# The experts' down bias moved from one seed per token tile into the expert blocks

### What does this kernel compute?

```python
probs = probs * mask                                   # top 2 of 8
probs = probs / (probs.sum(axis=-1, keepdims=True) + 1e-09)
g = jnp.einsum('nd,edf->nef', xf, gate_w) + gate_b
u = jnp.einsum('nd,edf->nef', xf, up_w) + up_b
h = jax.nn.silu(g) * u
expert_out = jnp.einsum('nef,efd->ned', h, down_w) + down_b
y = jnp.einsum('ne,ned->nd', probs, expert_out)
...
x = x + ffn(layernorm(x))                              # second residual
```

### What does the change do?

The eight bias rows are no longer loaded at the start; each block loads its expert's row, broadcast to 128 partitions, into one of two buffers. VectorE scales the buffer by the gates before it waits for the down projection, and the scaling of the block's rows becomes a multiply-add. The gates' transpose, the seed matmul, and the `y0` add are gone; `x2` itself is stored as the first output. TensorE waits for `slots_ready` where it waited for `y0_ready`.

```diff
-            sp.dma_start(bd_r[:, :], down_b).then_inc(self_in, 16)
...
             def store_y0(t, signal):
-                sp.wait_ge(y0_ready, t + 1)
-                sp.dma_start(out[bass.ds(t * P, P), :], y0[:, :]).then_inc(signal, 16)
+                sp.wait_ge(var2_ready, t + 1)
+                sp.dma_start(out[bass.ds(t * P, P), :], x2[:, :]).then_inc(signal, 16)
...
+            def load_down_bias(n, e):
+
+                if n >= 2:
+                    sp.wait_ge(y_ready, n - 1)
+                sp.dma_start(bd_b[n % 2][:, :], down_b[bass.ds(e, 1), :].squeeze(0).partition_broadcast(P)
+                             ).then_inc(down_bias_in[n % 2], 16)
...
                 load_ids(n)
                 if n == NSTAGE[2]:
                     store_y0(TA + 1, last_y0_stored)
-                load_bias(n)
+                e_last, e = e, load_bias(n)
+                load_down_bias(n - 1, e_last)
+            load_down_bias(NB - 1, e)
...
-                    free, count = ((y0_ready, t - 2), (o1_evac, 2 * (t - 1)), (var2_ready, t - 1),
+                    free, count = ((slots_ready, t - 2), (o1_evac, 2 * (t - 1)), (var2_ready, t - 1),
...
-                mm(aside[:, 0:E], ones_sq[:, :], chosen_sum[:, :], start=False, stop=True)
-                nc.tensor.transpose(aside[0:E, P:2 * P], gates[:, :], ident[:, :]).then_inc(rank_ps, 1)
-
-            def close_seed(t):
-
-                aside = place(t)
-                pe.wait_ge(gT_ready, t - 1)
-                mm(aside[:, 0:D], gatesT[:, :], bd_r[:, :], start=True, stop=True).then_inc(seed_ps, 1)
+                mm(aside[:, 0:E], ones_sq[:, :], chosen_sum[:, :], start=False, stop=True
+                   ).then_inc(rank_ps, 1)
...
             def block_weigh(n):
 
+                dve.wait_ge(ids_in[n % 3], 16 * (n // 3 + 1))
+                dve.wait_ge(down_bias_in[n % 2], 16 * (n // 2 + 1))
+                w.tensor_scalar(bd_b[n % 2][:, :], bd_b[n % 2][:, :], ids[:, n, 1:2], None, ALU.mult
+                                ).then_inc(down_bias_ready, 1)
+                dve.wait_ge(down_bias_ready, n + 1)
                 dve.wait_ge(down_ps, n + 1)
-                dve.wait_ge(ids_in[n % 3], 16 * (n // 3 + 1))
                 if n >= 2:
                     dve.wait_ge(rows_added, 16 * (n - 1))
-                w.tensor_scalar(y_rows[n % 2], bank[4][:, 0:D], ids[:, n, 1:2], None, ALU.mult).then_inc(y_ready, 1)
+                w.scalar_tensor_tensor(y_rows[n % 2], bank[4][:, 0:D], ids[:, n, 1:2], bd_b[n % 2][:, :],
+                                       ALU.mult, ALU.add).then_inc(y_ready, 1)
...
             def close_rank(t, aside):
                 dve.wait_ge(rank_ps, t - 1)
                 step(w.tensor_tensor(pos[:, :], aside[:, 0:E], region[:, :], ALU.add))
-                w.tensor_copy(gatesT[:, :], aside[0:E, P:2 * P]).then_inc(gT_ready, 1)
...
-            def close_y0(t, aside):
-
-                dve.wait_ge(seed_ps, t - 1)
-...
-                w.tensor_tensor(y0[:, :], aside[:, 0:D], x2[:, :], ALU.add).then_inc(y0_ready, 1)
```

More of the change, by code:

```diff
@@ L119, in perceiver_program @@
         bu_c = sb("bu_c", [P, E, FT])
-        bd_r = sb("bd_r", [E, D])
         biasT = sb("biasT", [P, 2, E * FT])
@@ L247, in perceiver_program @@
         gate_hit = sb("gate_hit", [P, TOPK, E])
-        gatesT = sb("gatesT", [E, P])
         before = sb("before", [P, P])
@@ L261, in perceiver_program @@
         xgT = zeros[:, :].rearrange("p (c k) -> p c k", c=DC)
-        y0 = sb("y0", [P, D])
+        bd_b = [sb(f"bd_b{i}", [P, D]) for i in range(2)]
         up_to = sb("up_to", [P, E, E])
@@ L325, in perceiver_program @@
             sem(n) for n in ("var2_ready", "rstd2_ready", "xn2_ready", "x2T_ps", "x2T_evac", "lg_ps", "lg_evac"))
-        lg_centred, lg_exp, chosen_ready, gates_ready, rank_ps, gT_ready, slots_ready, seed_ps, y0_ready = (
-            sem(n) for n in ("lg_centred", "lg_exp", "chosen_ready", "gates_ready", "rank_ps", "gT_ready",
-                             "slots_ready", "seed_ps", "y0_ready"))
+        lg_centred, lg_exp, chosen_ready, gates_ready, rank_ps, slots_ready = (
+            sem(n) for n in ("lg_centred", "lg_exp", "chosen_ready", "gates_ready", "rank_ps", "slots_ready"))
+        down_bias_in, down_bias_ready = [sem(f"down_bias_in{i}") for i in range(2)], sem("down_bias_ready")
         q1_bd_half_ready = sem("q1_bd_half_ready")
@@ L411, in body @@
                         store_xn2(s - 3, xn2_stored)
-                if not fixed or s >= 3:
-                    store_y0(s - 3, y0_stored)
+                        store_y0(s - 3, y0_stored)
             def load_ids(n):
@@ L429, in load_bias @@
                              ).then_inc(bias_in[n % 2], 16)
+                return e
+            def load_down_bias(n, e):
[3 more added lines that the diff above has]
+                             ).then_inc(down_bias_in[n % 2], 16)
             body(1)
@@ L458, in _ @@
             load_ids(0)
-            load_bias(0)
+            load_down_bias(0, load_bias(0))
             load_ids(1)
-            load_bias(1)
+            load_down_bias(1, load_bias(1))
             load_ids(2)
+            store_y0(TA - 1, y0_stored)
             sp.wait_ge(v_ps, B)
@@ L466, in _ @@
             load_expert(E - 1, 2, late_in[2])
-            store_y0(TA - 1, y0_stored)
-            load_bias(2)
+            e = load_bias(2)
             sp.wait_ge(slots_stored, 16 * TOPK * TA)
@@ L473, in _ @@
             load_ids(4)
-            load_bias(3)
+            e_last, e = e, load_bias(3)
+            load_down_bias(2, e_last)
+            store_y0(TA, last_y0_stored)
             store_xn2(TA, last_xn2_stored)
-            load_bias(4)
-            store_y0(TA, last_y0_stored)
+            e_last, e = e, load_bias(4)
+            load_down_bias(3, e_last)
             sp.wait_ge(last_slots_stored, 16 * TOPK)
@@ L482, in _ @@
             load_ids(6)
-            load_bias(5)
+            e_last, e = e, load_bias(5)
+            load_down_bias(4, e_last)
             store_xn2(TA + 1, last_xn2_stored)
-            load_bias(6)
+            e_last, e = e, load_bias(6)
+            load_down_bias(5, e_last)
             sp.wait_ge(last_slots_stored, 16 * TOPK * 2)
@@ L919, in close_weigh @@
                 elif not first(t, 2):
-                    pe.wait_ge(y0_ready, t - 2)
+                    pe.wait_ge(slots_ready, t - 2)
                 pe.wait_ge(attT_ready, t - 1)
@@ L955, in close_rank @@
                 pe.wait_ge(chosen_ready, t - 1)
-                pe.wait_ge(gates_ready, t - 1)
                 if not first(t, 2):
@@ L988, in attend_qk @@
                 if first(t, 1):
-                    pe.wait_ge(self_in, 16 * 8)
+                    pe.wait_ge(self_in, 16 * 7)
                 pe.wait_ge(x1T_evac, t)
@@ L1070, in body @@
                         close_weigh(t)
-                    if j == 3 and close and not is_last(t):
-                        close_seed(t)
             tile_loop(pe, step, 0, body)
@@ L1082, in _ @@
             block_gate(0, w)
-            close_seed(T - 1)
             turn(T - 1, BT - 1, 1)
             pe.wait_ge(late_in[1], 16)
-            pe.wait_ge(y0_ready, TA)
+            pe.wait_ge(slots_ready, TA)
             block_up(0, w)
@@ L1125, in _ @@
             block_down(2, w_last)
-            close_seed(T)
             w_last, w = w, block_weights(4)
@@ L1146, in _ @@
             block_up(5, w)
-            close_seed(T + 1)
             w_last, w = w, block_weights(6)
@@ L1400, in prepare_self @@
                 w.tensor_scalar(sbo_s[:, :], sbo_b[:, :], one_m_dw[:, 0:1], None, ALU.mult)
-                dve.wait_ge(self_in, 16 * 8)
+                dve.wait_ge(self_in, 16 * 7)
                 w.transpose(biasT[:, 0, :], bg_c[:, :, :].rearrange("p e f -> p (e f)"))
@@ L1556, in close_x2 @@
                 dve.wait_ge(rms_ready, t - 1)
+                if isinstance(t, int) and t == T + 1:
+                    dve.wait_ge(last_y0_stored, 16)
+                elif not (isinstance(t, int) and t <= 2):
+                    dve.wait_ge(y0_stored, 16 * (t - 2))
                 step(w.scalar_tensor_tensor(x2[:, :], aside[:, 0:D], rms[:, 0:1], x1b[:, :], ALU.mult, ALU.add))
@@ L1696, in body @@
                         attend_x1(t, x1b)
-                    if j == 3 and close and not is_last(t):
-                        close_y0(t, aside)
                     if j == 3 and attend:
@@ L1723, in _ @@
             invert_sums(B, 1)
-            close_y0(T - 1, bank[1])
             close_sums(T)
@@ L1764, in _ @@
             close_slots(T)
-            close_y0(T, bank[2])
             close_turn(T + 1)
@@ L1789, in _ @@
             block_up(5)
-            close_y0(T + 1, bank[7])
             block_hidden(5)
```

### Where does the old version spend its time?

One profiled execution on the slowest core, in us unless ns is written; L12 is line 12 of the kernel. 1 busy time (PEld: TensorE's weight loads), 2 busy tenths in 40 slices (PEclk: granted clock), 3 DMA queues, 4 the chain that ended last, 5 costly groups with the idle time before them and its releaser, 6 DMA issues.

```text
span 502.3 us, 11370 instructions
## 1 busy us (share of the span) xinstructions
PE 462.2 (92%) x3582; PEld 315.1 (63%) x3582; DVE 294.4 (59%) x1041; ACT 203.7 (41%) x569; POOL 185.5 (37%) x288
## 2 busy tenths in 40 slices
PE   7899999999899899999999999798777999999991
PEld 6457766677677677677677666365453555555551
DVE  4453444667667667667667787878845444444440
ACT  1255554653653654654654645324131222222220
POOL 4111123343343343343343326344532434434422
PEclk9799999999999999999999999999768999999997
DMA  8601814111711511511511016123143555555531
GB/s 262 200 23 46 274 43 141 49 35 34 163 35 34 160 36 34 157 39 33 159 38 31 21 35 200 54 74 65 25 124 74 127 125 127 126 125 127 125 74 21
DMA packets 37233, 46.15 MB, mean 92 GB/s; under 512 B 7896, under 2 KB 29408, under 8 KB 37200
## 3 DMA queue, kind: packets, MB, share of 16 engines
q1 hardware_dynamic: 31936, 39.55, 26.2%
q0 software_dynamic: 4928, 6.05, 7.5%
q10 hardware_dynamic: 336, 0.14, 0.2%
HBM read 39.78 MB, written 6.03 MB: 91 GB/s over the span
## 4 chain that ended last, share of the span: by engine, by line
PE 70%; DVE 12%; issue 8%; POOL 4%; DMA 3%; ACT 1%; POOLq 1%; SPq 0%; DVEq 0%
PE bank L730 10%; PE bank L744 9%; PE bank L882 8%; PE bank L910 7%; PE bank L891 7%; PE bank L811 6%; PE bank L826 4%; PE bank L994 2%; PE bank L844 2%; PE bank L787 2%; DVE attT_bd L1548 2%; PE bank L901 2%; PE bank L984 1%; PE bank L933 1%; PE bank L1022 1%
## 5 line engine op out<-in xcount | busy, mean ns | idle before, releaser
L1416 DVE CUSTOM_DVE_ANT_0 work<-bank,mask_add 128x257 f32<-128x257 f32 x128 | 49.5, 423 | 65.7 <-PE bank L811 65.1
L1268 ACT ACTIVATE work<-work,s_min 128x257 f32<-128x257 f32 x128 | 64.1, 502 | 40.3 <-DVE s_min L1416 40.3
L730 PE MATMUL bank<-arena,wk 128*128 128x256 f32 x256 | 63.8, 392 | 0.5 <-DMA arena<-in_ctxT 0.5
L744 PE MATMUL bank<-wv,arena 128*128 128x256 f32 x256 | 60.6, 379 | 0.1
L581 POOL DMA_INDIRECT out<-work,ids x23 | 36.8, 1598 | 51.5 <-DVE work L1534 45.6
L744 PEld LDWEIGHTS bank<-wv,arena 128*128 128x128 f32 x256 | 48.6, 190 | 7.1 <-DMA wv<-in_wvT 0.5
L730 PEld LDWEIGHTS bank<-arena,wk 128*128 128x128 f32 x256 | 46.0, 189 | 10.6 <-issue 3.9
L910 PE MATMUL bank<-arena,work 128*128 x184 | 47.5, 404 | 2.3 <-ACT work L1199 2.3
L882 PE MATMUL bank<-arena,zeros 128*128 x92 | 46.6, 630 | 2.0 <-issue 0.3
L910 PEld LDWEIGHTS bank<-arena,work 128*128 128x128 f32 x184 | 36.7, 202 | 15.7 <-issue 11.4
L560 POOL TENSOR_TENSOR spread<-same_query,p_inv 128x128 f32<-128x128 f32 x32 | 12.8, 399 | 85.0 <-DVE p_inv L1425 84.8
(11 more groups left out here) (227 smaller groups left out, 805.0 us busy)
## 6 DMA issues: line engine op xcount, KB each, us to landing
qT<-expert_bias SPq DMA_DIRECT2D x23, 512.0 KB, 4.0
arena<-in_ctxT SPq DMA_DIRECT2D x32, 256.0 KB, 2.8
arena<-in_gate_w SPq DMA_DIRECT2D x8, 512.0 KB, 4.2
arena<-in_up_w SPq DMA_DIRECT2D x8, 512.0 KB, 5.7
arena<-in_down_w SPq DMA_DIRECT2D x8, 512.0 KB, 8.1
x_all<-in_x SPq DMA_DIRECT2D x2, 512.0 KB, 6.9
expert_x<-xn SPq DMA_DIRECT2D x8, 128.0 KB, 1.7
out<-y SPq DMA_DIRECT2D x8, 128.0 KB, 1.7
```

Source lines behind the costliest of these rows:

```text
L730: ins = mm(bank[0][:, oc * KM:(oc + 1) * KM], wk[:, c, oc * P:(oc + 1) * P], ctx_b[j][:, c, :], start=(c == 0), stop=(c == DC - 1))
L744: ins = mm(bank[1][:, kt * D:(kt + 1) * D], ctx_b[j][:, c, kt * P:(kt + 1) * P], wv[:, c, :], start=(c == 0), stop=(c == DC - 1))
L1268: a.activation(p_exp[i][:, g, :], s_m[g][:, :], ACT.Exp, bias=s_min[:, g:g + 1], scale=-1.0, accum_out=p_sum[i][:, g:g + 1]).then_inc(exp_ ...
L1416: w.tensor_tensor_reduce(out=s_m[g][:, :], in0=bank[2 + g % 2][:, 0:K], in1=mask_add[:, :], scale=1.0, scalar=BIG, op0=ALU.add, op1=ALU.mi ...
```

### What were the times without the change?

| quantity | value |
|---|---|
| time, median of 3 (lowest to highest) | 504.35 us (501.99 to 504.4) |
| profiled execution: own time, span | 504.1 us, 502.3 us |
| mean granted TensorE clock | 0.97 |
| busy: TensorE, VectorE, ScalarE, GpSimd | 462.2, 294.4, 203.7, 185.5 us |
| 60 to 335 us (main loop, first blocks): TensorE, VectorE busy | 264.14, 189.19 of 275 us |
| 335 to 400 us (last two tiles beside blocks 1 to 8) | 53.77, 39.53 of 65 us |
| 400 to 502 us (blocks alone): TensorE, VectorE busy, DMA share | 90.66, 38.63 of 102 us, 0.48 |
| gate and up bias of a block, 512 KB broadcast, issue to landing | 4.0 us |
| longest waits of TensorE: on `h_rows` before turn | 7.9 us, 3 times |

### What happened to the run time?

Slower: a run takes 0.68% more time than it did.

| | before | after |
|---|---|---|
| time, median of 20 runs (lowest to highest) | 503.11 us (501.58 to 504.4) | 506.28 us (503.61 to 508.88) |
| profiled execution: own time, span | 504.1, 502.3 us | 505.95, 504.0 us |
| TensorE, VectorE busy | 462.2, 294.4 us | 460.2, 297.1 us |
| mean granted TensorE clock | 0.97 | 0.964 |

The ratio is 1.0068, 95% interval 1.0055 to 1.0081: the change costs 0.7%, or 3.2 us by the medians. TensorE lost 2.0 us of work and the kernel became slower.

What follows compares the result with a forecast made beforehand. TensorE was taken to bound the kernel where work goes away; 4.6 us from the main loop plus 0.5 us from the last two tiles: 504.35 - 5.1, about 499.3 us. Predicted 499.5 us, between 496.8 and 502.8 us.

Steps and rivals of the forecast that it cites:

- Six tiles give 6 x (0.62 + 0.15), about 4.6 us: Main loop, six tiles closed before the last two: each loses a 0.62 us seed and a 0.15 us transpose.
- I count that stage as 0.5 us gained: Last two tiles: dropped add, copy and seed, less 0.4 us scalings in blocks 0 to 2, gain 0.5 us.
- The blocks alone stay as they are: Long run of blocks: TensorE sets the 6.19 us period, the scaling falls into VectorE's idle time, so no change.
- The way in which it could become slower: Blocks: loads delay scatters; at 1.7 us, 17 blocks lose 0.4 us each, about 506 us; slower over 0.5%: chance 0.09.

### Why was the prediction wrong?

The forecast was 499.5 us, faster; the kernel took 506.28 us against 503.11 us, slower by 0.68% (0.55 to 0.81%). Two costs ate more than the gain: one exchanged wait, the largest loss in the traces (4.0 us), and the new work for the bias in the blocks. The change without either gained 0.42%, 2.1 us; the wait costs 0.49%, 2.5 us, and loads and scalings of the bias cost 0.61%, 3.1 us.

The wait: TensorE used to wait for `y0_ready` before it wrote bank 1 again; the change put `slots_ready` there. Inside the main loop the two are as good as each other: TensorE has no idle time ahead of the v projection, which waits for them, before or after (0.0 us in all from 60 to 310 us). In the hand-over to the blocks VectorE signals the old one before, and the new one after, an exponential of ScalarE and the slots of the tile. The up projection of block 0 then sat idle for 4.92 us and ran at the low clock, 3.77 instead of 1.98 us. With only this wait exchanged for one on the bank's last reader, the changed kernel took 504.8 us, level with before (ratio 0.9997 to 1.0041). The kernel before with only this wait added took 508.06 us, 0.9% slower. By the same sums the change with the wait and without the work for the bias would be level with before too (-0.42 + 0.49%), but no run has that kernel.

Step by step:

- **"Six tiles give 6 x (0.62 + 0.15), about 4.6 us" of the main loop: the mechanism was right, the size was not.** By the trace the loop gave 0.41 us per closed tile, and the stretch from the key projection of batch 1 to the gate projection of block 0 gave 2.1 us at best (282.57 to 280.49 us). The 0.62 us of the seed were read from the chain, but 0.22 us of idle time at the loop's jump had been hidden behind it, and the transpose, estimated at 0.15 us, was worth under 0.05 us. Only five of the six seeds lie ahead of the first gate projection. In five of the six profiles without the seed the clock also fell once at the end of the loop and took 1.6 us, so that 0.5 us of those 2.1 were left. With all seeds gone and nothing put in their place, in a kernel without down bias and without the new wait, the time fell by 0.42% (0.14 to 0.7%), or 2.1 us. That is the whole gain that was there, against 5.1 us in the forecast.
- **"I count that stage as 0.5 us gained", of the last tiles beside the first blocks: this step failed, and with it the sign.** It added up instructions and never asked where the new signal comes in VectorE's order, in the hand-over from the loop to the blocks: the exchanged wait appears nowhere in the forecast. It also put the scalings at 0.4 us for each of blocks 0 to 2, 1.2 us, and gave the loads no term in its sum, where both together cost 3.1 us. From the gate projection of block 0 to the one of block 7, 78.6 us became 84.6 us. 4.0 us of that is the exchanged wait. About 0.4 us is the scaling of the bias for blocks 1 and 2 on VectorE's chain (0.8 us: that stretch takes 17.46 us with the scalings, 16.65 us with only the loads) less the saved add and copy (17.04 us before). Another 0.4 us stands ahead of the transpose of block 5, and 0.5 us less ahead of the last tile's self-attention scores, where the kernel before with only the wait added is 0.5 us shorter as well. Some 1.6 us more are a clock that rose later near the end of this stretch; the kernel before with only the wait added showed that too (9.39 us, against 7.90 us before and 9.53 us after, from the transpose of block 5 to the gate projection of block 7), and the change with TensorE kept busy during the wait did not (8.07 us), so it varies between profiles and isn't put down to the bias.
- **The blocks alone stay as they are: right.** 110.77 us before, 110.95 us after; the period stays 6.19 us and the 0.35 us scaling falls into idle time of VectorE.
- **The way in which it could become slower, scatters delayed by the 128 KB loads until they outlast the period: did not happen.** Their median landing went from 3.9 to 4.1 us, not by 1.0 us or more. That this path was to give about 506 us, near the measured 506.28 us, is chance. The loads are not free all the same, but in the hand-over, where a gather is on the chain: counted from the transpose of block 3, the rows of block 5 reached TensorE after 8.23 to 8.55 us in the five profiles with the loads and after 7.71 to 7.99 us in the three without.

The sum in ratios: removal alone -0.42%, loads +0.25%, scalings +0.36%, the wait +0.49%, together +0.68%. Each term is the difference of two neighbouring kernels, so they add up by construction. The wait, and loads and scalings taken together (0.61%, 3.1 us), each divide two kernels whose intervals don't meet; loads and scalings are not told apart by the times. In the traces 0.8 to 0.9 us of the 3.1 us are the two scalings on the chain and 0.3 to 0.5 us the later gather; 1.3 us is a clock that rose earlier in the one profile without the bias, which may be chance, so more than half of the 3.1 us has no shown cause. So two things were missed: the wait, without which the kernel is level with before, and that the block side gives back the whole gain even then.

What stays open is why the clock fell at the end of the main loop in five of six profiles without the seed and in neither of the two with it. The idle time just ahead of it is nearly the same, 0.53 + 0.39 us without and 0.65 + 0.39 us with the seed. The kernels with the seed kept the full clock both times, the changed kernel once out of two. The Trainium skill, TensorE: Matmul & The Clock Gate, Part 1 (What's actually happening), says that the check of TensorE's activity runs freely and isn't restarted with a kernel, so that the same kernel changes clock at other places from run to run. The traces agree in this: the same code reached the key projection of batch 1 at 28.00 us in one profile and at 29.36 us in another, with a granted clock of 0.82 and of 0.53 from 16 to 20 us. Whether the seed made the fall less likely, two profiles don't tell.

### What carries over to other kernels?

A semaphore that stands in for another must be compared by place in the signalling engine's program, at every spot that waits for it: the hand-over after a loop has its own order. Wait for the last reader of the buffer, not for a later milestone that happens to imply it. An instruction that an in-order queue loses is worth its distance to the next start less what it hid, and work moved from eight places to 23 is free only where the engine that gets it is off the chain.

### What did the runs show of the hardware?

- An idle stretch costs twice: of 3.8 us that the 4.92 us wait added, 2.4 us were won back by ten matmuls whose result nobody reads, which kept the granted clock at 1.00 and the next projection at 1.98 instead of 3.77 us.
- After the same two short gaps of 0.53 and 0.39 us, the granted clock stayed at 1.00 (2.4 GHz) in one profile and fell in another of the same code: 0.62 in the mean of the next 4 us, a part of them at 1.2 GHz.
- A loop's jump back left TensorE idle for 0.21 to 0.27 us, seen only in the kernels without the seed ahead of it, at each of the four jumps and not at the loop's exit.
- A 128 KB load that broadcasts one row of 1 KB to all partitions landed in 4.0 us, no sooner than the 512 KB one (3.8 us): a quarter of the bytes did not take a quarter of the time.
- Beside such loads the gather of the 128 rows of block 5 landed in 5.17 to 5.49 us (five profiles), without them in 4.64 to 4.93 us (three profiles).
